# Gated graph network: the adjacency product with split weights, its result turned through DRAM, and four streams in place of two

## The edit

The aggregation now takes `adj`, split into a rounded part and a remainder, as the stationary operand, and the state, split too by ScalarE (`tok_hi`) and VectorE (`tok_lo`), moves: three passes for each half of the features, six matmuls of 128x512. Its result has nodes on the partitions, so VectorE transposes it in blocks (`turn_a`), and a second store and eight loads through DRAM put it with features on the partitions. The aggregation is made two slots ahead of its use, between the fourth and the fifth gate product. There are four streams in place of two, with some buffers shared among them. ScalarE in place of VectorE normalises finished groups. The first three slots keep the old form. The loads of the start and the order of the end change too.

```diff
-    STREAMS = 2
+    STREAMS = 4
     ITERS = GROUPS // STREAMS
     SLOTS = STREAMS * T
+    COUNT = ITERS * SLOTS
     PASSES = ((0, 0), (0, 1), (1, 0))
...
+    DIRECT = 3
+
     with ExitStack() as ctx:
         def sb(name, shape, dt=F32):
...
         ident = sb("ident", [P, P])
...
+        turned = sb("turned", [P, C, GB, NQ, Q])
+        turned_a = sb("turned_a", [P, C, GB, NQ, Q])
         back = [nc.dram_tensor(f"back{s}", (C, GB, NQ, Q, NQ, Q), F32, kind="Internal").ap()
                 for s in range(STREAMS)]
-        x_res = [sb(f"x_res{s}", [P, GB, D]) for s in range(STREAMS)]
-        h0 = [sb(f"h0_{s}", [P, C, TOK]) for s in range(STREAMS)]
+        back_a = [nc.dram_tensor(f"back_a{m}", (C, GB, NQ, Q, NQ, Q), F32, kind="Internal").ap()
+                  for m in range(2)]
+        tok = [sb(f"tok{m}", [P, C, GB, P]) for m in range(2)]
+        tok_parts = sb("tok_parts", [P, 2, C, TOK], F32R)
+        full_a = [sb(f"full_a{m}", [P, C, TOK]) for m in range(2)]
+        ytok = [sb(f"ytok{s}", [P, C, GB, P]) for s in range(STREAMS)]
         h = [sb(f"h{s}", [P, C, TOK]) for s in range(STREAMS)]
-        feat = [sb(f"feat{s}", [P, 2, C, TOK], F32R) for s in range(STREAMS)]
+        feat = sb("feat", [P, 2, C, TOK], F32R)
         y = [sb(f"y{s}", [P, GB, D]) for s in range(STREAMS)]
...
+        half_stats = {s: sb(f"half_stats{s}", [P, GB, C, 6]) for s in (1, 2)}
         minus_mean = sb("minus_mean", [P, 1])
+
+
+        x_last = {s: raw[n][:, :, :].rearrange("p (c k) d -> p c (k d)", c=C)
...
-            def swap(q):
-                qi, qk = q
-                s, t = where(qk)
-                to, landed = (tok[s], tok_in[s]) if t < T - 1 else (ytok[s], ytok_in[s])
-                for c in range(C):
...
-                    sp.wait_ge(sent[s][c], sent_by(qi, t))
-                    for j in range(NQ):
-                        sp.dma_start(to[j * Q:(j + 1) * Q, c, :, :].rearrange("f b (i e) -> f (b i) e", i=NQ),
-                                     back[s][c, :, :, :, j, :].rearrange("b i f e -> f (b i) e")
-                                     ).then_inc(landed[c], 16)
-
-            def slot(i, k, first, last):
-                q = before(i, k)
-                if q:
-                    swap(q)
-                if k < STREAMS and not last:
...
-                    load_x(i + 1, k)
-                if k in (2, 3) and not last:
-                    sp.wait_ge(h_done, by_slot(i, k - 2, C - 1))
...
+            def to_dram(store, blocks, c, signal):
+                sp.dma_start(store[c].rearrange("b i f j e -> (i f) b (j e)"),
+                             blocks[:, c, :, :, :].rearrange("p b j e -> p b (j e)")).then_inc(signal, 16)
+
+            def send_state(q, c):
+                s, _ = where(q)
+                sp.wait_ge(turn_done, by_slot(q, c))
+                to_dram(back[s], turned, c, sent[c])
+
+            def state_home(q, c):
+                s, t = where(q)
+                to, landed = (tok[q[1] % 2], tok_in[q[1] % 2]) if t < T - 1 else (ytok[s], ytok_in[s])
+                if at(q, 0):
+                    sp.wait_ge(a_done, by_slot((0, 2), C - 1))
+                sp.wait_ge(sent[c], sent_by(q))
+                for j in range(NQ):
+                    sp.dma_start(to[j * Q:(j + 1) * Q, c, :, :].rearrange("f b (i e) -> f (b i) e", i=NQ),
+                                 back[s][c, :, :, :, j, :].rearrange("b i f e -> f (b i) e")
+                                 ).then_inc(landed[c], 16)
+
+            def send_aggregate(q, c):
+                sp.wait_ge(a_turned, a_turned_by(q, c))
+                to_dram(back_a[q[1] % 2], turned_a, c, sent_a[c])
+
+            def aggregate_home(q, c):
+                m = q[1] % 2
+                sp.wait_ge(sent_a[c], sent_a_by(q))
+                for j in range(NQ):
+                    sp.dma_start(full_a[m][j * Q:(j + 1) * Q, c, :].rearrange("f (n e) -> f n e", e=Q),
+                                 back_a[m][c, :, :, :, j, :].rearrange("b i f e -> f (b i) e")
+                                 ).then_inc(full_a_in[m][c], 16)
...
+            def loads(q, last):
+                i, k = q
+                if k > SLOTS - STREAMS and not last:
+                    load_h0(i + 1, k - 1 - (SLOTS - STREAMS))
+                    sp.wait_ge(tok_lo_done, tok_split_by(later(q, 1), C - 1))
+                    load_x(later(q, 3))
+                if k == 0:
+                    if at(q, 0):
+                        sp.wait_ge(a_done, by_slot((0, 1), C - 1))
+                    else:
+                        sp.wait_ge(tok_lo_done, tok_split_by(later(q, 1), C - 1))
+                    load_x(later(q, 3))
+                    load_h0(i, STREAMS - 1)
...
+            def slot(q, last):
+                made, ahead = later(q, -1), later(q, 1)
+                if at(q, DIRECT - 1):
+                    for c in range(C):
+                        send_aggregate(ahead, c)
+                if within(ahead, DIRECT):
+                    for c in range(C):
+                        aggregate_home(ahead, c)
+                if within(made):
+                    for c in range(C):
+                        send_state(made, c)
+                loads(q, last)
+                if within(made):
+                    for c in range(C):
+                        state_home(made, c)
+                if within(later(q, 2), DIRECT + 1):
+                    for c in range(C):
+                        send_aggregate(later(q, 2), c)
...
-            def aggregate(i, k):
-                s, t = where(k)
-                if t == 0:
-                    pe.wait_ge(x_loaded[s], x_loaded_by(i, s))
-                for c in range(C):
-                    if t > 0:
-                        pe.wait_ge(tok_in[s][c], tok_in_by(i, t - 1))
+            def aggregate(q):
+
+                for c in range(C):
+                    pe.wait_ge(tok_lo_done, tok_split_by(q, c))
+                    if at(q, DIRECT):
+                        pe.wait_ge(a_lo_done, by_slot(later(q, -1), C - 1))
+                    else:
+                        pe.wait_ge(a_turned, a_turned_by(later(q, -1), c))
+                    for n, (w, d) in enumerate(PASSES):
+                        mm = pe.matmul(ps_a[:, c, :], adj_parts[:, w, :], tok_parts[:, d, c, :],
+                                       start=n == 0, stop=n == len(PASSES) - 1)
+                    mm.then_inc(a_done, 1)
...
+            def direct_aggregate(q):
+                k = q[1]
+                pe.wait_ge(adj_in, 16)
+                pe.wait_ge(x_in[k % 2], x_in_by(q))
+                if k:
+                    pe.wait_ge(a_lo_done, by_slot(later(q, -1), C - 1))
+                for c in range(C):
                     for b in range(GB):
-                        state = (x_in[s][:, b, c * P:(c + 1) * P] if t == 0
-                                 else tok[s][:, c, b, :])
-                        mm = pe.matmul(ps_a[:, c, b * N:(b + 1) * N], state, adj[:, :], start=True, stop=True)
+                        mm = pe.matmul(ps_a[:, c, b * N:(b + 1) * N], tok[k % 2][:, c, b, :], adj[:, :],
+                                       start=True, stop=True)
                     mm.then_inc(a_done, 1)
...
+            def slot(q):
+                start_up = at(q, 0)
+                made, ahead = later(q, -1), later(q, 1)
 
                 if start_up:
-                    first_aggregate()
                     first_u3()
+                    direct_aggregate(q)
                     first_w4()
                 else:
-                    pe.wait_ge(feat_lo_done, by_fed(i, k, C - 1))
+                    pe.wait_ge(feat_lo_done, by_slot(q, C - 1))
                     for o in range(C):
-                        pe.wait_ge(r_sig, by_slot(*before(i, k), o))
-                        gate(ps_r, o, "u3", feat[s], True, False).then_inc(u_done, 1)
...
                 for o in range(C):
                     if not start_up:
-                        pe.wait_ge(tanh_done, by_slot(*before(i, k), o))
-                    product(ps_c, o, "w5", a, True, False)
-                pe.wait_ge(rh_lo_done, by_slot(i, k, 1))
+                        pe.wait_ge(tanh_done, by_slot(made, o))
+                    mm = product(ps_c, o, "w5", a, True, False)
+                mm.then_inc(w5_done, 1)
+                if not within(ahead, DIRECT):
+                    direct_aggregate(ahead)
+                elif within(later(q, 2), DIRECT + 1):
+                    aggregate(later(q, 2))
+                pe.wait_ge(rh_lo_done, by_slot(q, C - 1))
                 for o in range(C):
                     product(ps_c, o, "u5", rh, False, True).then_inc(c_done, 1)
-
-                aggregate(*after(i, k))
+                if at(ahead, DIRECT - 1):
+                    pe.wait_ge(adj_lo_ready, 1)
+                    aggregate(later(q, 2))
...
-            def feed(i, k, c):
-
-                s, t = where(k)
```

(222 more changed lines are left out.)

571 lines of the change are left out of this document (271 added, 300 removed).

## The program it belongs to

```python
h = x                                        # (128, 128, 256), float32
for _ in range(3):
    a_in = jnp.einsum('nm,bmd->bnd', in_mat, h)
    a_out = jnp.einsum('nm,bmd->bnd', out_mat, h)
    av = jnp.concatenate([a_in, a_out], axis=-1)
    z = jax.nn.sigmoid(_lin(av, w3_w, w3_b) + _lin(h, u3_w, u3_b))
    r = jax.nn.sigmoid(_lin(av, w4_w, w4_b) + _lin(h, u3_w, u3_b))
    hv = jnp.tanh(_lin(av, w5_w, w5_b) + _lin(r * h, u5_w, u5_b))
    h = (1.0 - z) * h + z * hv
x = _layernorm(x + h, axis=-1)
```

## The kernel as it stood

| | before |
|---|---|
| median of three runs | 1496.35 us (1496.34 to 1497.8) |
| profiled execution, its own time | 1497.09 us |
| span of the profile | 1495.3 us |
| TensorE busy | 1486.9 us (99%) |
| VectorE busy | 1091.1 us (73%) |
| ScalarE busy | 833.7 us (56%) |
| DMA queue of SyncE, share of 16 engines | 46.4% |
| chain that ended last, TensorE's share | 98% |

### Profiler output for the unedited kernel

One profiled execution on the slowest core, in us unless ns is written; L12 is line 12 of the kernel. 1 busy time (PEld: TensorE's weight loads), 2 busy tenths in 40 slices (PEclk: granted clock), 3 DMA queues, 4 the chain that ended last, 5 costly groups with the idle time before them and its releaser, 6 DMA issues.

```text
span 1495.3 us, 21569 instructions
## 1 busy us (share of the span) xinstructions
PE 1486.9 (99%) x7355; PEld 1259.9 (84%) x7355; DVE 1091.1 (73%) x1974; ACT 833.7 (56%) x1359; POOL 60.4 (4%) x75
## 2 busy tenths in 40 slices
PE   9999999999999999999999999999999999999998
PEld 7888888888888888888888888888888888888887
DVE  6767768686786867768677686777777767777677
ACT  5555555555555555555555555555555555555555
POOL 0001000010000100001000010000100001000010
PEclk9999999999999999999999999999999999999999
DMA  5444544535444453544535445454444545444434
GB/s 171 102 97 99 133 106 112 126 84 140 98 118 120 98 140 84 125 114 103 136 96 121 105 109 129 102 133 99 109 120 108 130 101 120 110 108 123 94 62 114
DMA packets 521893, 168.17 MB, mean 112 GB/s; under 512 B 406672, under 2 KB 504848, under 8 KB 521872
## 3 DMA queue, kind: packets, MB, share of 16 engines
q1 hardware_dynamic: 521440, 167.71, 46.4%
q10 hardware_dynamic: 432, 0.20, 0.0%
HBM read 101.26 MB, written 66.58 MB: 112 GB/s over the span
## 4 chain that ended last, share of the span: by engine, by line
PE 98%; DVE 0%; DMA 0%; SPq 0%; ACT 0%; issue 0%; POOLq 0%; POOL 0%; DVEq 0%; ACTq 0%
PE ps_r L307 35%; PE ps_c L307 34%; PE ps_z L307 17%; PE ps_a L324 11%; DMA raw_w<-w_t 0%; PE ps_c L385 0%; PE ps_r L339 0%; PE ps_z L385 0%; DVE cand L640 0%; DVE a L612 0%; DVE cand L646 0%; SPq L268 0%; SPq L264 0%; POOLq L34 0%; ACT cand L484 0%
## 5 line engine op out<-in xcount | busy, mean ns | idle before, releaser
L640 DVE TENSOR_TENSOR cand<-cand,h 128x512 f32<-128x512 f32 x190 | 130.9, 689 | 328.2 <-ACT cand L484 328.2
L484 ACT ACTIVATE cand<-ps_c,gate_bias 128x512 f32<-128x512 f32 x190 | 130.9, 689 | 381.9 <-PE ps_c L307 379.9
L307 PE MATMUL ps_r<-feat,u_parts 128*128 128x512 f32 x1140 | 283.2, 397 | 0.0
L307 PE MATMUL ps_r<-a,w_parts 128*128 128x512 f32 (+1 forms) x1152 | 276.4, 389 | 0.2 <-DVE a L612 0.2
L307 PE MATMUL ps_z<-a,w_parts 128*128 128x512 f32 x1140 | 273.8, 389 | 0.0
L307 PE MATMUL ps_c<-rh,u_parts 128*128 128x512 f32 (+1 forms) x1140 | 272.6, 388 | 0.0
L307 PE MATMUL ps_c<-a,w_parts 128*128 128x512 f32 (+1 forms) x1140 | 272.5, 388 | 0.0
L307 PEld LDWEIGHTS ps_r<-a,w_parts 128*128 128x128 f32 x1152 | 215.4, 188 | 46.0 <-DVE a L612 0.6
L307 PEld LDWEIGHTS ps_z<-a,w_parts 128*128 128x128 f32 x1140 | 214.0, 188 | 44.4
L307 PEld LDWEIGHTS ps_c<-a,w_parts 128*128 128x128 f32 x1140 | 213.3, 188 | 44.0
L307 PEld LDWEIGHTS ps_c<-rh,u_parts 128*128 128x128 f32 x1140 | 213.3, 188 | 43.9
(11 more groups left out here) (76 smaller groups left out, 999.1 us busy)
## 6 DMA issues: line engine op xcount, KB each, us to landing
back<-turned SPq DMA_DIRECT2D x190, 256.0 KB, 2.6
tok<-back SPq DMA_DIRECT2D x512, 64.0 KB, 2.3
h<-x_feat SPq DMA_DIRECT2D x31, 512.0 KB, 4.0
x_in<-x_tok SPq DMA_DIRECT2D x31, 512.0 KB, 3.7
ytok<-back SPq DMA_DIRECT2D x248, 64.0 KB, 2.3
x_res<-x_tok SPq DMA_DIRECT2D x30, 512.0 KB, 4.6
out<-y SPq DMA_DIRECT2D x30, 512.0 KB, 3.1
raw_w<-w_t SPq DMA_DIRECT2D x2, 512.0 KB, 6.7
```

The lines of the kernel that those rows point to most:

```text
L307: last = pe.matmul(ps[:, o, tokens], wt[name][:, w, c, o * P:(o + 1) * P], parts[:, d, c, tokens], start=begin and c == 0 and n == 0, stop ...
L484: nc.scalar.activation(cand[:, o, :], ps_c[:, o, :], ACT.Tanh, bias=gate_bias[:, 2, o:o + 1]).then_inc(tanh_done, 1)
L640: nc.vector.tensor_tensor(cand[:, c, :], cand[:, c, :], h_of(q[1])[:, c, :], ALU.subtract).then_inc(diff_done, 1)
```

## A guess before measuring

The prediction took TensorE, never idle mid-kernel, as the bound: 0.34 to 0.43 us less a slot over 93 slots gives 32 to 40 us, so 1456 to 1464 us; forecast 1460 us, range 1447 to 1488.

## Measured

New time over old: 0.9848, so faster.

The changed kernel takes 1474.19 us (median of four runs, 1472.01 to 1475.52) against 1496.42 us before: ratio 0.9848, interval 0.9836 to 0.9861. It is 22 us faster, inside the predicted range but 14 us above the predicted 1460.

A forecast was written before the change was run, and what follows sets the result against it.

The forecast's parts named there:

- the upper of the two sums: TensorE's saving over 93 slots, forecast as 32 to 40 us; the upper counts 0.43 us a slot.
- The aggregation removes 0.34 us a slot, and 0.43 us if the extra behind the old form goes too: On TensorE, aggregation falls from 1.70 to 1.36 us; the extra is 0.09 us in the product just behind it.
- Everything added lies beside TensorE's path if it fits in a slot of about 15.0 us: Added work on VectorE, ScalarE and SyncE costs no time if it fits in each slot of about 15.0 us.
- VectorE gains 2.6 us a slot and keeps about 0.5: VectorE's two splits and two turns add about 2.6 us a slot, leaving about 0.5 us of its 3.45 us tanh wait.
- SyncE's loop is 12.8 us and about 1 us for the other loads, 13.8 of 15.0: SyncE, the tightest new loop: two trips of store, landing and eight loads, plus other loads, fit in the slot.
- The first term: SyncE's two trips a slot, each 2.35 us from store to first load back and 4.04 us issuing eight loads: 12.8 us.
- The second: SyncE's other loads, beside the two trips: about 1 us a slot.
- The slow case, small transfers that delay each other by 1.2 us each: Doubled small transfers make SyncE's loop 16.2 us, 0.7 above the present 15.5, and the kernel about 1560 us; slower had chance 0.10.
- The latency of the aggregate is covered by two slots: The aggregate turns two slots ahead of its use, so its latency was claimed to be covered.

## Afterwards

### Why the prediction was right, and where it was off

The prediction was 1460 us, 1447 to 1488, faster with a chance of 0.88. The kernel took 1474.2 us against 1496.4. The direction and the range hold. The main cause of the gain is the one named: TensorE's slot went from 15.40 to 14.96 us, as the aggregation fell from 1.70 to 1.36 us and the product behind it from 2.82 to 2.72. Over 93 slots that is 41 us, the upper of the two sums (40).

The main cause of the missing 12 us is that SyncE's serial trip through DRAM runs over the slot where large loads share the transfer engines with its small transfers. Trips of 16 to 19 us in three or four slots of a round of 12 use up the lead of the aggregate, and ten slots lose 12.2 us. With the same issues bringing 16 KB in place of 256 or 512 KB, the kernel took 1461.35 us, 12.8 less, and no slot was late. So none of it is lost without the bytes of these loads. SyncE's jump back to the start of its loop also lengthens one trip of each round; without the large loads no slot was late for it.

- **The aggregation removes 0.34 us a slot, and 0.43 us if the extra behind the old form goes too.** Right: 0.44 us.
- **Everything added lies beside TensorE's path if it fits in a slot of about 15.0 us.** This step failed in ten slots, where SyncE's trips did not fit. Elsewhere the added work is hidden.
- **VectorE gains 2.6 us a slot and keeps about 0.5.** The gain is right: the splits of the state took 126.0 us and the turns of the aggregate 121.6 us, 2.66 us a slot in 93. What it keeps is more: it is idle for 187.8 us of the span, about 2.0 us a slot. Its wait for the tanh fell from 328.2 us to 6.7, and it waits 135.4 us for ScalarE's rounding of the aggregate. With the loads of a round cut to 16 KB each no slot was late, and VectorE was just as busy (1289.2 us).
- **SyncE's loop is 12.8 us and about 1 us for the other loads, 13.8 of 15.0.** The first term was right: 13.2 us in slots without large loads. The second was the mis-sized term. Four issues hold SyncE for 2.7 us, and the eight loads behind them take 6.5 us in place of 4.0, so that such a trip takes 17.2 us: 4.0 us for the other loads, not 1. The prediction counted the issues of the loads and not the time for which their bytes keep the engines. That is what counts: with the issues moved to ScalarE's queue the eight loads took 4.04 us again, but the first of them began 7.3 us after the store in place of 2.45, and the kernel took 1515.3 us.
- **A term that the sum leaves out: the jump of SyncE's program.** Once a round SyncE jumps back to the start of its loop, and its next instruction runs 3.0 to 3.5 us later (0.24 to 0.30 in the kernel before). The loads of the aggregate then begin 4.2 to 4.7 us after their store, in place of 2.45, in the longest trip of the round (17.8 to 18.8 us). With loads of 16 KB the jump took 4.1 us and no slot was late, so the jump alone does not make one late. The large loads on SyncE's queue without the jump were not tried, so its share of the 12 us stays open.
- **The slow case, small transfers that delay each other by 1.2 us each.** Not so: in slots without large loads a store takes 2.45 us to the first load back, against 2.35 before, though the transfers have doubled. (Its sum also took the slot before as 15.5 us; it was 15.40.) It is the large loads that delay the small ones, and only in part of the round.
- **The latency of the aggregate is covered by two slots.** Covered for a trip of 13 us, not for several of 16 to 19 in a row. The aggregate then came up to 2.8 us late to ScalarE, whose program order put the tanh and a copy behind it; in the longest of the late slots TensorE stood for 2.6 us and then ran 12 matmuls in 4.2 us in place of 2.72, at a granted clock of 0.67 on the average of these 5 us.
- **Start and end are not in the sum.** The start is 0.5 us longer and the end 4.8 us, from the last slot's first product to the end of the span (27.8 us against 23.0). The trace shows part of it; no run has tried it:

```profile
1455.34 1.69 PE L418 MATMUL ps_c<-rh,u_parts 128*128 128x256 f32 x12 [1.94 <-DVE rh L770]
```

In the last slot of the changed kernel (TensorE's timeline, idle time in brackets) TensorE waits 1.94 us for VectorE's remainder, since VectorE turns two halves and takes the moments of a finished group ahead of it.

The change has no reserve left: with the aggregation cut to two matmuls a slot, 84 us less work for TensorE, the kernel took 1487.9 us, no less than with six. With the loads of a round cut to 16 KB each, the same cut brought 44 us (1461.4 to 1417.7).

What stays open: why the kernel with two matmuls is 14 us slower than with six. TensorE is idle 60.8 us more and its mean granted clock is 0.984 against 0.997, worth 19 us by an estimate from clock and span, but the shares of waits and clock are not separated.

### What to carry to other kernels

When a trip through DRAM is put beside the bottleneck, sum up the issuing queue's own loop slot by slot, with its waits for landings, and compare the fullest slots with the period, not the mean slot. Price a large load in such a loop by the time its bytes hold the transfer engines, not by its issue, and don't expect another queue to remove it. A lead of two slots buys one late trip (one of 18.6 us, with loads of 16 KB, cost nothing), but several late trips in a row come through to the in-order engine that reads the result, and stop what stands behind it. Count the jump of a loop into the issuing queue's trip, and look whether its next instruction comes late.

### What the runs showed of the hardware that was not expected

- Issuing was slowed by what was ahead in the queue: eight loads of 64 KB took 4.04 us to issue with no large transfer ahead, 5.4 to 7.0 us behind loads of 256 and 512 KB, and 4.08 us behind as many loads of 16 KB.
- The same loads on another engine's queue slowed less the issues (4.04 us in one such slot) than the landing: there a store took 7.3 us to its first load back, in place of 2.45.
- Fewer matmuls made the kernel slower: 372 less, and 1487.9 us in place of 1474.2 (one run).
- SyncE's jump back to the start of its loop held it for 3.0 to 3.5 us, 4.1 us with loads of 16 KB, and 0.24 to 0.30 us in the kernel before. With the loads issued by ScalarE, which makes SyncE's loop shorter, it was 0.28 to 0.34 us. The profile counts 47 packets on one of its instruction queues (q14) in the changed kernel, 22 with the loads issued by ScalarE and 10 in the kernel before; that the jump waits for instructions is likely by this, but no run tried it.
